# One block for the attention matrix, the neighbour passes and the layers of a graph network

### What does this kernel compute?

```python
# x: 10000 x 512, 2500 edges (src, dst), sorted by dst; D = 512
for l in range(3):                                   # graph network
    h_neigh = segment_sum(h[src], dst) / deg
    rst = relu(h @ W_self[l] + h_neigh @ W_neigh[l] + b[l])
    h = rst / max(norm(rst), 1e-12)
...
kv = einsum('bhsr,bhsd->bhrd', phi_k, v)             # attention: one matrix per head
num = einsum('bhqr,bhrd->bhqd', phi_q, kv)
out = num / den @ Wp + bp                            # kv @ Wp is folded into one matrix M
```

### What does the change do?

The six stages become one block. Their tiles come from one shared set of buffers (`Room`); the sums and products of the neighbour passes use the PSUM banks that held pass a's accumulators, the layers and the matrix use four others. No barrier and no clearing of semaphores stands between the stages; each engine runs from one stage into the next, and waits by name for what it needs: the gathers for the stores of h, the scatters for the stores of p, TensorE for the split weights. A layer's sync engine no longer waits for its last stores. In the matrix, the loads of Wv, Wp and bv are issued ahead of that of `after`, and `src` is copied as soon as its own load has landed.

```diff
-def build_neighbours(nc, k, arg, l, N, E):
-    with Pass(nc, f"z{l}") as w:
...
+def neighbours(w, k, arg, l, N, E, room, rows_ready, stored, weights_ready, start):
+    got, split, same, first_run, agg, aggs, z = room.got, room.split, room.same, room.first_run, room.agg, room.aggs, room.z
+    pagg, pz = room.pagg, room.pz
...
+    def sync(sp):
+        if ahead:
+            weights_ready(sp)
+            ahead.load(sp)
+        for r in range(J):
+            sp.wait_ge(z_out[r], 16 * (T // J))
...
     # gpsimd, then scalar, tensor, vector
+        rows_ready(pool)
         for n in range(AHEAD):
             gather(n)
+        stored(pool)
         for s in range(-2, T):
             body(s, s % J)
...
+        start.scalar(act)
...
+        start.tensor(pe)
...
+        start.vector(dve)
         dve.memset(agg[:, 1, :, :], 0.0).then_inc(carry_zero, 1)
...
+def layer(w, k, arg, l, N, E, room, weights_ready):
...
         for i in range(2):
             load_pair(sp, pin, k.ps[l - 1], 0, 2 * i, p_in[i])
         steps(sp, body)
-            for i in range(2):
-                sp.wait_ge(h_out[i], 32 * G)
-                sp.wait_ge(p_out[i], 32 * G)
...
+        weights_ready(pe)
         steps(pe, body)
+    def rows_ready(pool):
+        for i in range(2):
+            pool.wait_ge(h_out[i], 32 * G)
+    def stored(pool):
+        for i in range(2):
+            pool.wait_ge(p_out[i], 32 * G)
...
+def attention_matrix(w, k, arg, acc, m_hi, m_lo, N, E, room):
...
     # sync
         sp.dma_start(cols[:, :, :], ...)
-            sp.dma_start(after[:, :], ...)
         sp.dma_start(wv[:, :, :], ...)
         sp.dma_start(wp[:, :, :], ...)
         sp.dma_start(bv[:, :], ...)
+        sp.dma_start(after[:, :], ...)
         sp.dma_start(k.drow[:, :], ...)
         ahead.load(sp)
-            sp.wait_ge(row_in, 16)
...
     # vector
         dve.wait_ge(sum_full, 1)
         dve.tensor_copy(ksum[:, :], bank[0][:, :]).then_inc(sum_done, 1)
+        dve.wait_ge(cols_in, 16)
+        dve.tensor_copy(k.src[:, :], cols[:, :, 0]).then_inc(edge_step, 1)
...
+    def rows_ready(pool):
+        pool.wait_ge(edge_step, 1)
+    def stored(pool):
+        pool.wait_ge(edge_step, 9)
+    def weights_ready(sp):
+        sp.wait_ge(ahead.lo_done, 1)
+    def at_scalar(act):
+        act.wait_ge(edge_step, 4)
+    def at_tensor(pe):
+        pe.wait_ge(a_done, C)
+        pe.wait_ge(ahead.lo_done, 1)
+    def at_vector(dve):
+        dve.wait_ge(row_in, 16)
+        dve.wait_ge(edge_step, 9)
...
+def build_chain(nc, k, arg, acc, m_hi, m_lo, N, E):
+    with Pass(nc, "n") as w:
+        room = Room(w, acc, E)
+        m = attention_matrix(Part(w, "m"), k, arg, acc, m_hi, m_lo, N, E, room)
+        z0 = neighbours(Part(w, "z0"), k, arg, 0, N, E, room, m.rows_ready, m.stored, m.weights, m.start)
+        l1 = layer(Part(w, "l1"), k, arg, 1, N, E, room, z0.weights)
+        z1 = neighbours(Part(w, "z1"), k, arg, 1, N, E, room, l1.rows_ready, l1.stored, nothing, Start(nothing, l1.weights, nothing))
+        l2 = layer(Part(w, "l2"), k, arg, 2, N, E, room, z1.weights)
+        z2 = neighbours(Part(w, "z2"), k, arg, 2, N, E, room, l2.rows_ready, l2.stored, nothing, Start(nothing, l2.weights, nothing))
         block = w.block()
     # on each engine: m, z0, l1, z1, l2, z2, one after the other
```

More of the change, by code:

```diff
@@ L649, in _, with __init__, sb, sem @@
             groups(dve, body)
-def build_neighbours(nc, k, arg, l, N, E):
+@dataclass
+class Start:
+    scalar: object
+    tensor: object
+    vector: object
+@dataclass
+class Stage:
+    sync: object
+    gpsimd: object
+    scalar: object
+    tensor: object
+    vector: object
+    weights: object
+    rows_ready: object = None
+    stored: object = None
+    start: object = None
+class Part:
+    def __init__(self, w, name):
+        self.w, self.name = w, name
+        self.pool_waited, self.dve_waited, self.sp_waited = w.pool_waited, w.dve_waited, w.sp_waited
+    def sb(self, name, shape, dt=F32):
+        return self.w.sb(f"{self.name}_{name}", shape, dt)
+    def sem(self, name):
+        return self.w.sem(f"{self.name}_{name}")
+class Room:
+    def __init__(self, w, acc, E):
+        T, PE1 = E // PT, PT + 1
+        self.raw = [w.sb("w_raw", [P, C, D])]
+        shared = w.sb("shared", [P, 5 * C, D])
+        self.wv, self.wp, self.a, self.at, self.mf = (shared[:, i * C:(i + 1) * C, :] for i in range(5))
+        self.pin, self.h, self.pout = (shared[0:PT, i * J:(i + 1) * J, :] for i in range(3))
+        self.junk, self.z = shared[0:PT, 3 * J:3 * J + 2, :], shared[0:PT, 4 * J:5 * J, :]
+        self.ss, self.floor, self.rnorm = (w.sb(n, [PT, J]) for n in ("ss", "floor", "rnorm"))
+        self.ht = [w.sb(f"ht{i}", [P, 2, C, PT], F32R) for i in "hl"]
+        self.got = w.sb("got", [PT, T, D])
+        self.split = [w.sb(f"split{i}", [PT, 2, D], F32R) for i in "hl"]
+        self.same = w.sb("same", [PT, 2, PE1], F32R)
+        self.first_run = w.sb("first_run", [P, 2, PE1])
+        self.agg = w.sb("agg", [P, 2, C, PE1])
+        self.aggs = [w.sb(f"aggs{i}", [P, 2, C, PE1], F32R) for i in "hl"]
+        self.gathered = [w.sem(f"gathered{i}") for i in range(T)]
+        self.pagg, self.pz = acc[0:2], acc[2:4]
+        self.pt, self.pp = ([w.ps(f"{n}{i}") for i in range(2)] for n in ("pt", "pp"))
+def neighbours(w, k, arg, l, N, E, room, rows_ready, stored, weights_ready, start):
     T = E // PT
@@ L658, in build_neighbours @@
     AHEAD = 2 * J
-    with Pass(nc, f"z{l}") as w:
[L661 to L708, removed]
-                gather(n)
[L710 to L749, removed]
-                        for i in range(2):
[L751 to L796, removed]
@@ L799, in build_layer @@
-def build_layer(nc, k, arg, l, N, E):
+    ahead = Weights(w, [arg["L0_gnn_W_self"][l + 1]], kept=k.w_self, raw=room.raw) if l < 2 else None
+    got, split, same, first_run, agg, aggs, z = room.got, room.split, room.same, room.first_run, room.agg, room.aggs, room.z
+    pagg, pz = room.pagg, room.pz
+    gathered = room.gathered
+    split_hi, split_lo, same_done, first_done, sum_full, carry_zero, agg_done, agg_hi, agg_lo, z_full, z_done = (w.sem(n) for n in (
+        "split_hi", "split_lo", "same_done", "first_done", "sum_full", "carry_zero", "agg_done", "agg_hi", "agg_lo", "z_full", "z_done"))
@@ new lines, in neighbours, with ok, steps, gpsimd @@
+    z_out = [w.sem(f"z_out{i}") for i in range(J)]
+    def ok(n):
+        return not isinstance(n, int) or 0 <= n < T
+    def steps(eng, body):
+        tile_steps(eng, body, -J, T, T // J, 1)
+    def sync(sp):
[4 more added lines that the diff above has]
+            sp.wait_ge(z_out[r], 16 * (T // J))
+    def gpsimd(pool):
+        def gather(n):
+            pool.indirect_dma_start(out=got[:, n, :], out_offset=None, in_=k.hs[l][:, :],
+                                    in_offset=bass.IndirectOffsetOnAxis(ap=k.src[:, n:n + 1], axis=0)).then_inc(gathered[n], 16)
+        def body(s, j):
+            n = s + AHEAD + 2
+            if ok(n) and n >= AHEAD:
+                gather(n)
+            n, q = s, j
+            if ok(n):
+                pool.wait_ge(z_done, n + 1)
+                pool.indirect_dma_start(out=k.ps[l][:, :], in_offset=None, in_=z[:, q, :], compute_op=ALU.add,
+                                        out_offset=bass.IndirectOffsetOnAxis(ap=k.rows[:, n:n + 1], axis=0)).then_inc(z_out[q], 16)
+        rows_ready(pool)
+        for n in range(AHEAD):
+            gather(n)
+        stored(pool)
+        for s in range(-2, T):
+            body(s, s % J)
@@ new lines, in scalar, with body @@
+    def scalar(act):
+        def body(s, j):
+            n, jn = s + 2, (j + 2) % J
+            if ok(n):
+                act.wait_ge(gathered[n], 16 * (l + 1))
+                need(act, sum_full, n - 1)
+                act.activation(split[0][:, j % 2, :], got[:, n, :], ACT.Copy).then_inc(split_hi, 1)
+            if ahead and isinstance(s, int) and s >= T - C:
+                ahead.split_chunk_hi(act, s - (T - C))
+            n, r = s + 1, slot2(j + 1)
+            if ok(n):
+                act.wait_ge(agg_done, C * (n + 1))
+                need(act, z_full, n - 1)
+                act.activation(aggs[0][:, r, :, :], agg[:, r, :, :], ACT.Copy).then_inc(agg_hi, 1)
+            q = j % 2
+            if ok(s):
+                act.wait_ge(z_full, s + 1)
+                need(act, z_out[j], 16 * ((s - j) // J))
+                act.activation(z[:, j, :], pz[q][0:PT, :], ACT.Identity, scale=k.rdeg[:, s:s + 1]).then_inc(z_done, 1)
+        start.scalar(act)
+        for s in range(-2, T):
+            body(s, s % J)
@@ new lines, in tensor, with body @@
+    def tensor(pe):
+        def body(s, j):
+            n, r = s + 1, slot2(j + 1)
+            if ok(n):
+                pe.wait_ge(same_done, n + 1)
+                pe.wait_ge(split_lo, n + 1)
+                need(pe, agg_done, C * (n - 1))
+                for c in range(C):
```

(301 more changed lines are left out.)

203 lines of the change are left out of this document (24 added, 179 removed).

### Where does the old version spend its time?

The page is one execution under the profiler, slowest core; times in us unless marked ns, Lnnn a source line. Parts: engine busy times, 40 slices in busy tenths (PEclk is TensorE's granted clock), DMA queues, the critical chain, the costliest instruction groups (busy, mean ns, idle before and its releaser), DMA issues. The chain is left out here.

```text
span 2714.7 us, 47091 instructions
## 1 busy us (share of the span) xinstructions
PE 2507.0 (92%) x13266; PEld 2107.3 (78%) x13266; DVE 1631.2 (60%) x3868; ACT 1126.2 (41%) x2237; POOL 1267.0 (47%) x1681
## 2 busy tenths in 40 slices
PE   5999999999999999967699979799975899999997
PEld 4888888888888888856588867688864688888886
DVE  4555554554554554436455546455654798898886
ACT  2323223233233232223344424344433777777773
POOL 2445345444445453427322237222265767767762
PEclk9999999999999999988899989899987999999999
DMA  6333444334443334336577756677756444444441
GB/s 165 99 92 102 140 103 105 95 91 126 120 106 101 91 102 139 92 98 130 129 238 238 240 173 104 207 237 242 228 121 120 121 136 144 139 141 143 142 139 54
DMA packets 180049, 375.40 MB, mean 138 GB/s; under 512 B 84455, under 2 KB 84583, under 8 KB 176895
## 3 DMA queue, kind: packets, MB, share of 16 engines
q1 hardware_dynamic: 107968, 322.79, 39.1%
q0 software_dynamic: 72000, 51.68, 11.3%
HBM read 174.24 MB, written 220.21 MB: 145 GB/s over the span
## 5 line engine op out<-in xcount | busy, mean ns | idle before, releaser
L571 DVE SCALAR_TENSOR_TENSOR a_ztl<-a_ring,a_zb,a_zth 128x500 fp32r<-128x500 f32 x160 | 116.3, 737 | 348.3 <-ACT a_zth L484 348.3
L87 PE MATMUL l_pp<-w_self_h,l_hth 128*125 128x512 f32 x640 | 266.7, 417 | 0.6 <-DVE l_htl L883 0.6
L89 PE MATMUL a_ring<-a_xth,a_w_lo 128*128 128x500 f32 x640 | 254.1, 397 | 0.0
L89 PE MATMUL l_pp<-w_self_h,l_htl 128*125 128x512 f32 x640 | 253.8, 397 | 0.0
L87 PE MATMUL a_ring<-a_xth,a_w_hi 128*128 128x500 f32 x640 | 249.3, 390 | 4.2 <-issue 4.2
L88 PE MATMUL l_pp<-w_self_l,l_hth 128*125 128x512 f32 x640 | 253.0, 395 | 0.0
L506 ACT ACTIVATE a_gz<-a_ring 125x256 f32<-125x256 f32 x320 | 122.4, 382 | 306.0 <-PE a_ring L89 306.0
L88 PE MATMUL a_ring<-a_xtl,a_w_hi 128*128 128x500 f32 x640 | 249.2, 389 | 0.0
L888 DVE TENSOR_TENSOR l_pout<-l_pp,bias 125x512 f32<-125x512 f32 x160 | 110.7, 692 | 213.4 <-PE l_pp L89 213.4
L900 ACT ACTIVATE l_h<-l_pin,l_rnorm 125x512 f32<-125x512 f32 x160 | 115.7, 723 | 264.6 <-POOL l_rnorm L863 264.6
L861 POOL TENSOR_SCALAR l_floor<-l_ss 125x1 f32<-125x1 f32 x160 | 38.0, 237 | 395.0 <-DVE l_junk L875 395.0
(11 more groups left out here) (230 smaller groups left out, 7672.9 us busy)
## 6 DMA issues: line engine op xcount, KB each, us to landing
l_pin<-kept_p SPq DMA_DIRECT2D x80, 448.0 KB
kept_h<-l_h SPq DMA_DIRECT2D x80, 448.0 KB
kept_p<-l_pout SPq DMA_DIRECT2D x80, 448.0 KB
kept_xb<-in_x SPq DMA_DIRECT2D x20, 1000.0 KB, 6.3
kept_xb<-bp POOLq DMA_DIRECT2D x20, 1000.0 KB, 22.9
a_x<-in_x SPq DMA_DIRECT2D x20, 896.0 KB
kept_h<-a_xn SPq DMA_DIRECT2D x40, 448.0 KB
kept_p<-a_pout SPq DMA_DIRECT2D x40, 448.0 KB
```

The source lines that it names most:

```text
L87: pe.matmul(out, a_hi, b_hi, start=first, stop=False)
L89: return pe.matmul(out, a_lo, b_hi, start=False, stop=last)
L571: dve.scalar_tensor_tensor(zt[1][:, m, :], ring[m][:, 0:GT], zb[:, i, m:m + 1], zt[0][:, m, :].bitcast(F32), ALU.add, ALU.subtract).then_i ...
```

### How long did it take before?

| | |
|---|---|
| median of 3 runs | 2715.24 us (2710.94 to 2718.05) |
| the profiled execution: its own time | 2716.54 us |
| the profiled execution: span | 2714.7 us |
| TensorE busy (PE) | 2507.0 us, 92% |
| VectorE busy (DVE) | 1631.2 us, 60% |
| ScalarE busy (ACT) | 1126.2 us, 41% |
| GpSimd busy (POOL) | 1267.0 us, 47% |
| TensorE clock granted, mean | 0.967 of full speed |

### What was predicted before the run?

TensorE is busy for 92% of the span, so only its idle time between stages can shrink: 30, 6 and 5 us sum to 41 us saved, giving 2674 us, between 2656 and 2694.

### What happened to the run time?

Faster: a run takes 0.99% less time than it did.

The changed kernel takes 2687.06 us, median of 4 runs (2684.48 to 2690.34); the kernel before, beside it on the same chip, 2713.92 us, median of 4 runs (2710.94 to 2718.05; the forecast was counted from 2715.24, the median of the first three). The ratio is 0.9901, 95% interval 0.9882 to 0.9920: 27 us faster. The forecast was 41 us. The span of the profiled execution is 2688.8 us.

What follows compares the result with a forecast made beforehand.

Steps and rivals of the forecast that it cites:

- Layer to neighbours: Two joints from a layer to the neighbour pass: gap 3 us instead of 14.9, plus 3 us for half-clock matmuls; 30 us in all.
- Matrix to neighbours: One joint, matrix to first neighbour pass: gathers landed before the split, some 9 us sooner, but may delay weights; 6 us counted.
- Loading the weights first adds nothing: In the matrix's loads: weights first gains nothing, since the vector work still needs all the small loads.
- Neighbours to layer: Two joints from neighbour pass to layer: only the barrier goes, 2 to 3 us each, 5 in all; most idling stays.
- The rival, early gathers that collide with late work: Layer tails and matrix loads stretch, 5 us at each of five joints, 41 us gain lost: 2740 us; chance of slower 0.03.

### Why was the prediction right and its sum too large?

The measured time, 2687.06 us, is faster as forecast and lies in the range of 2656 to 2694 us, but 13 us above the 2674 us given. The main cause of the gain is that the gathers behind each layer start when h is stored, while TensorE still works on the layer's last tiles: TensorE's idle time at the two joints fell from 14.89 and 13.38 us to 3.50 and 3.25. With those gathers alone held until p was stored, and still no barrier, it was 12.82 and 12.59 us, and the kernel's ratio to the kernel before went from 0.9901 to 0.9976: some 17 to 20 us, most of the gain, are this early start. A joint here is the place where one stage ends and the next starts.

- **Layer to neighbours, 15 us at each joint.** The mechanism was right, and so was its first part: a gap of 3 us was forecast, with the store of h landing 2.5 us after its issue; 3.50 and 3.25 were measured, the first gather 3.45 us after that issue. The second part, 3 us at each joint for matmuls that no longer run at the lower clock, was too large. With a gap of only 3.50 us the granted clock was still 0.57 in the 10.6 us behind it (0.53 in the 12 us behind the old gap of 14.89), close to the lower of the two levels, 1.2 GHz. From the first matmul to the first finished tile it took 10.26 us instead of 11.20, and 9.55 instead of 9.98 at the second joint: 1.4 us in all instead of 6. Even that lies within the spread: over the traces of all six kernels run it took 9.98 to 11.20 us after gaps of 12.6 to 14.9 us, and 9.55 to 10.65 after gaps of 3.1 to 3.5.
- **Matrix to neighbours, a gain of 6 us.** This is the step that failed: it came out as a loss of 3.7 us. That the gathers share the DMA engines with the matrix's loads was named, and priced at 3 us against 9 us saved by having the rows there when the matrix is split. The 9 us came: from the arrival of W_neigh, the last load that the matrix's stage needs, to the first matmul of the neighbour pass it took 8.9 us instead of 18.0. But the sharing cost 12.7 us: W_neigh arrived 35.5 us after the stage's first matmul instead of 22.8. With these gathers held until the vector work on the edge indices was done, and nothing else changed, W_neigh arrived after 23.3 us, the 9 us stayed (9.0), the stage from the matrix's first matmul to the neighbour pass's took 32.2 us instead of 44.4, and the ratio fell to 0.9857 (0.9839 to 0.9875): on the chip of that run, where the kernel before takes 2724 us, the change would have been worth 39 us. Part of the cost could have been sized ahead. The loads were already what this stage waited for: ScalarE had idled 20.74 us for W_neigh. And in the trace before, from 1225 to 1240 us, 2.04 MB of gathers took 48.4% of the DMA engines' time, 7.3 us. As an estimate from these rows, that is a delay of about 7 us where 3 were counted; beside the loads the gathers then took 11.9 us.
- **Loading the weights first adds nothing.** Right on the time, but the reason given, that the vector work still needs all the small loads, is not what the runs show. The new order alone, in the kernel before, gave a ratio of 1.0001 (0.9991 to 1.0012), and the old order put back into the changed kernel 0.9912. It made the sync engine stand 7.79 us at the issue of `drow`, the load ahead of W_neigh, instead of 1.43, and 20.02 us beside the gathers, yet W_neigh arrived at the same time: 23.0 us against 22.8 without gathers, 35.5 against 34.9 with them. With the new order alone the vector work that needs the small loads was done by 1210.5 us, and VectorE then idled 6.21 us until ScalarE had the high part of W_neigh: the stage waits for W_neigh.
- **Neighbours to layer, 5 us at two joints.** Right: 3.7 and 1.5 us. The layer needs the scattered rows, so 18.21 and 18.99 us of waiting stay. The size is uncertain: the two traces with this barrier have 42.3 and 42.1 us in all, the four without it 36.7 to 40.3.
- **Not forecast:** at the one barrier left, ahead of the last pass, TensorE's wait was 26.01 us instead of 23.90, GpSimd's 11.21 instead of 9.85. The change is not shown to be the reason: the kernel before with only the order of its loads changed, which keeps all its barriers, has 26.35 and 11.42 us there.
- **The rival, early gathers that collide with late work,** had been priced at 5 us at each of five joints. It held at one joint, at 12.7 us, and not where the gathers meet the layers' last stores: from its first matmul to its last, layer 1 took 261.2 us instead of 261.1, layer 2 260.6 instead of 260.4.

The Trainium skill, page "DMA: Bandwidth & Descriptors", section "Issuing engines are not separate DMA queues", says that DMAs of the scalar, sync and gpsimd engines "run on the same 16 DMA engines and interleave with each other". This case's traces agree: the gathers that GpSimd issued delayed by 12.7 us a load that the sync engine had issued.

### What carries over to other kernels?

Letting a transfer start early pays where the DMA engines have room, as under a layer bound by TensorE (their share was 0.45 over the last 6.9 us of layer 1), and costs where the stage is itself waiting for loads, as in the matrix: there, add up the engine time of what would share the stretch, and hold back what is not needed first. A long issue on a queue, here 20.02 us, says where the issuing engine stands and need not be what the end depends on; follow the landing of the last load instead. When barriers go, ask for each joint what the next stage really needs: an early output (h) gave 9 us at a joint, the barrier itself 1 to 4 by these traces. At the matrix, gathers that no longer stood behind the end of the stage gave 9 us, and starting them sooner still, beside the loads, took 12 away.

### What did the runs show of the hardware that was not expected?

- The issue of one load on the sync engine's queue took 0.95, 1.43, 7.70, 7.79 or 20.02 us, by what stood ahead of it: the long ones only behind the load of 2500 single words, itself behind 2 MB of weights, and the longest beside the gathers. The arrival of the last load followed the gathers alone.
- Beside the matrix's loads the gathers moved 2.42 MB in 2125 packets and took 33.6% of 16 engines for 35.5 us, so 90 ns a packet, and 11.9 us of all engines: 203 GB/s. In the kernel before, from 1225 to 1240 us, they moved 2.04 MB in 1864 packets in 7.3 us of all engines, so 62 ns a packet. The loads reached 406 GB/s in slices of the stretch with the gathers held.
- A gap of 3.50 us in TensorE's work was followed by a granted clock of 0.57 over the next 10.6 us, one of 3.25 us by 0.67 over 10.3 us, though the clock had been 1.00 ahead of each. In the kernel before, gaps of 14.89 and 13.38 us were followed by 0.53 over 12 us and 0.62 over 11 us: the much shorter gaps won little.
